# Edge and network stages of a graph network: more gathers ahead, a dense pass in halves, a network turn in a new order

### What is the reference?

```python
h = maximum(layernorm(x), 0)
# first layer
mi = segment_sum(ew * h[src], dst); mo = segment_sum(ew * h[dst], src)
t = concatenate([mi, mo, h], axis=1)              # 192 features
for W, b, g, be in four_layers:                   # 192->64, then 64->64 three times
    t = tanh(layernorm(t @ W + b) * g + be)
x = x + t
h = maximum(layernorm(x), 0)
# second layer: two graph convolutions
for Wf, bf, Ws, bs, gamma, beta in two_layers:
    z = concatenate([h[dst], h[src], edge_attr])
    m = sigmoid(z @ Wf + bf) * softplus(z @ Ws + bs)
    h = relu(batchnorm(segment_sum(m, dst)) * gamma + beta + h)
out = x + h
```

### What was edited?

AHEAD goes from 25 to 31: 48 more gathers are issued before the first scatter, and so 48 fewer between the scatters. In the dense pass VectorE's row sums are made in quarters, two blocks ahead and between the quarters of the normalisation; the centring and the sums of squares are each in two halves. In the network the loop over eight steps is replaced by a turn written out stage by stage. The squares and sums of a block's first layer, and its inverse root, are made during the turn before, with statistics (m_first), semaphores and a scratch tile (blk, free in this stage) of their own, and the first scaling is put ahead of the last layer's.

```diff
-AHEAD = 25
+AHEAD = 31
...
+def inner(l, j, q):
+
+    return Q * (LAYERS - 1) * j + Q * (l - 1) + q + 1
...
+            def layer_root(u, l, j):
+                if exists(j, u):
+                    waits((S[f"m_zss{u}"], inner(l, j, Q - 1)))
+                    inv_std(m_stat[:, u, :, :], S[f"m_rstd{u}"])
+
+            def first_root(u, j):
+                if exists(j, u):
+                    waits((S[f"m_fss{u}"], Q * j + Q))
+                    inv_std(m_first[:, u, :, :], S[f"m_frs{u}"])
+
             def m_turn(j, jp):
                 step.begin(j)
-                for k in range(STEPS):
-                    if unit(k, j):
-                        u, l, jb = unit(k, j)
-                        waits((S[f"m_zss{u}"], nth(l, jb, Q - 1)),)
-                        inv_std(m_stat[:, u, :, :], S[f"m_rstd{u}"])
+                if isinstance(j, int) and j == 0:
+                    first_root(0, 0)
+                    first_root(1, 0)
+                for l in (1, 2):
+                    for u in range(2):
+                        layer_root(u, l, j)
+                for u in range(2):
+                    first_root(u, j + 1)
+                    layer_root(u, 3, j)
...
-            def p_front(m):
-                dve.wait_ge(S[f"p_x{m % 3}"], landed(m // 3, m))
-                step(v.tensor_reduce(out=f_stat[:, 0, :], in_=cols(pre_x[m % 3]), axis=AX.X, op=ALU.add))
-                step(v.tensor_scalar(out=f_stat[:, 0, :], in0=f_stat[:, 0, :], scalar1=1.0 / D, scalar2=None,
+            def x_sums(m, q):
+                if q == 0:
+                    dve.wait_ge(S[f"p_x{m % 3}"], landed(m // 3, m))
+                v.tensor_reduce(out=f_stat[:, 0, q * GC:(q + 1) * GC], in_=cols(pre_x[m % 3][:, q * W:(q + 1) * W]),
+                                axis=AX.X, op=ALU.add).then_inc(S["p_sum"], 1)
+
+            def x_means(m):
+                dve.wait_ge(S["p_sum"], Q * (m + 1))
+                step(v.tensor_scalar(out=f_stat[:, 1, :], in0=f_stat[:, 0, :], scalar1=1.0 / D, scalar2=None,
                                      op0=ALU.mult))
-                v.tensor_tensor(out=cols(pre_x[m % 3]), in0=cols(pre_x[m % 3]), in1=b8(f_stat[:, 0, :]),
+
+            def centre(m, h):
+                part = cols(pre_x[m % 3][:, h * 2 * W:(h + 1) * 2 * W])
+                v.tensor_tensor(out=part, in0=part, in1=b8(f_stat[:, 1, h * 2 * GC:(h + 1) * 2 * GC]),
                                 op=ALU.subtract).then_inc(S["p_xc"], 1)
 
-            def p_back(m):
+            def square_sums(m, h):
                 dve.wait_ge(S["p_sq"], m + 1)
-                v.tensor_reduce(out=f_stat[:, 2, :], in_=cols(pre_sq), axis=AX.X, op=ALU.add)\
+                v.tensor_reduce(out=f_stat[:, 2, h * 2 * GC:(h + 1) * 2 * GC],
+                                in_=cols(pre_sq[:, h * 2 * W:(h + 1) * 2 * W]), axis=AX.X, op=ALU.add)\
                     .then_inc(S["p_ss"], 1)
-                dve.wait_ge(S["p_ss"], m + 1)
+
+            def inv_stds(m):
+                dve.wait_ge(S["p_ss"], 2 * (m + 1))
                 step(v.tensor_scalar(out=f_stat[:, 3, :], in0=f_stat[:, 2, :], scalar1=1.0 / D, scalar2=EPS,
                                      op0=ALU.mult, op1=ALU.add))
                 newton(step, f_stat[:, 3, :], f_stat[:, 4, :], f_stat[:, 5, :])
-                for q in range(Q):
-                    part = cols(pre_x[m % 3][:, q * W:(q + 1) * W])
-                    v.scalar_tensor_tensor(out=part, in0=part, scalar=0.0, in1=b8(f_stat[:, 4, q * GC:(q + 1) * GC]),
-                                           op0=ALU.max, op1=ALU.mult).then_inc(S["p_nrm"], 1)
-
-            p_front(0)
+
+            def normalise(m, q):
+                part = cols(pre_x[m % 3][:, q * W:(q + 1) * W])
+                v.scalar_tensor_tensor(out=part, in0=part, scalar=0.0, in1=b8(f_stat[:, 4, q * GC:(q + 1) * GC]),
+                                       op0=ALU.max, op1=ALU.mult).then_inc(S["p_nrm"], 1)
+
+            for q in range(Q):
+                x_sums(0, q)
+            x_means(0)
+            for h in range(2):
+                centre(0, h)
+            for q in range(Q):
+                x_sums(1, q)
...
-                    p_front(m + 1)
-                p_back(m)
+                    x_means(m + 1)
+                for h in range(2):
+                    if m + 1 < NB:
+                        centre(m + 1, h)
+                    square_sums(m, h)
+                inv_stds(m)
+                for q in range(Q):
+                    normalise(m, q)
+                    if m + 2 < NB:
+                        x_sums(m + 2, q)
...
-            def reduce_sq(u, l, j, q):
-                dve.wait_ge(S[f"m_zsq{u}"], nth(l, j, q))
-                v.tensor_reduce(out=m_stat[:, u, 0, q * GC:(q + 1) * GC], in_=cols(z_sq[u][:, q * W:(q + 1) * W]),
-                                axis=AX.X, op=ALU.add).then_inc(S[f"m_zss{u}"], 1)
+            def row_sums(u, l, j, q):
+                if exists(j, u):
+                    dve.wait_ge(S[f"m_zsq{u}"], inner(l, j, q))
+                    v.tensor_reduce(out=m_stat[:, u, 0, q * GC:(q + 1) * GC],
+                                    in_=cols(z_sq[u][:, q * W:(q + 1) * W]), axis=AX.X, op=ALU.add)\
+                        .then_inc(S[f"m_zss{u}"], 1)
+
+            def first_sums(u, j):
+                if exists(j, u):
+                    for q in range(Q):
+                        dve.wait_ge(S[f"m_fsq{u}"], Q * j + q + 1)
+                        v.tensor_reduce(out=m_first[:, u, 0, q * GC:(q + 1) * GC],
+                                        in_=cols(blk[u][:, q * W:(q + 1) * W]), axis=AX.X, op=ALU.add)\
+                            .then_inc(S[f"m_fss{u}"], 1)
 
             def scale(u, l, j, q):
-                dve.wait_ge(S[f"m_rstd{u}"], LAYERS * j + l + 1)
-                wait(dve, S[f"m_zt{u}"], nth(l, j, q) - Q)
-                z = y_in[u][:, q * W:(q + 1) * W] if l == 0 else psum[4 * u + q][:, :]
-                v.tensor_tensor(out=cols(z_nrm[u][:, q * W:(q + 1) * W]), in0=cols(z),
-                                in1=b8(m_stat[:, u, 3, q * GC:(q + 1) * GC]), op=ALU.mult)\
-                    .then_inc(S[f"m_zn{u}"], 1)
+                if exists(j, u):
+                    if l:
+                        dve.wait_ge(S[f"m_rstd{u}"], (LAYERS - 1) * j + l)
+                    else:
+                        dve.wait_ge(S[f"m_frs{u}"], j + 1)
+                    wait(dve, S[f"m_zt{u}"], nth(l, j, q) - Q)
+                    z = psum[4 * u + q][:, :] if l else y_in[u][:, q * W:(q + 1) * W]
+                    stat = m_stat if l else m_first
+                    v.tensor_tensor(out=cols(z_nrm[u][:, q * W:(q + 1) * W]), in0=cols(z),
+                                    in1=b8(stat[:, u, 3, q * GC:(q + 1) * GC]), op=ALU.mult)\
+                        .then_inc(S[f"m_zn{u}"], 1)
+
+            def add_input(u, j, jp):
+                if exists(j, u):
+                    dve.wait_ge(S[f"m_x{u}{jp}"], 8 * j - 8 * jp + final(j, u))
+                    for q in range(Q):
+                        c = slice(q * W, (q + 1) * W)
+                        dve.wait_ge(S[f"m_back{u}"], Q * j + q + 1)
+                        v.tensor_tensor(out=x_in[jp][u][:, c], in0=psum[4 * u + q][:, :],
+                                        in1=x_in[jp][u][:, c], op=ALU.add).then_inc(S[f"m_out{u}"], 1)
 
             def m_turn(j, jp):
-                for k in range(STEPS):
-                    u, l, _ = due(k, j)
-                    this, before = unit(k, j), unit(k - 1, j)
+                for q in range(Q):
+                    scale(0, 0, j, q)
+                add_input(0, j - 1, 1 - jp)
+                for q in range(Q):
+                    scale(1, 3, j - 1, q)
+                for q in range(Q):
+                    row_sums(0, 1, j, q)
+                    scale(1, 0, j, q)
+                add_input(1, j - 1, 1 - jp)
+                for l in (1, 2):
                     for q in range(Q):
-                        if this and l:
-                            reduce_sq(*this, q)
-                        if before:
-                            scale(*before, q)
-                    if l == 0 and exists(j - 1, u):
-                        for q in range(Q):
-                            c = slice(q * W, (q + 1) * W)
-                            dve.wait_ge(S[f"m_back{u}"], Q * (j - 1) + q + 1)
-                            if q == 0:
-                                dve.wait_ge(S[f"m_x{u}{1 - jp}"], 8 * j + 8 * jp - 16 + final(j - 1, u))
-                            v.tensor_tensor(out=x_in[1 - jp][u][:, c], in0=psum[4 * u + q][:, :],
-                                            in1=x_in[1 - jp][u][:, c], op=ALU.add).then_inc(S[f"m_out{u}"], 1)
-                    soon = coming(k + 1, j)
-                    if soon:
-                        for q in range(Q):
-                            reduce_sq(*soon, q)
-
-            for q in range(Q):
-                reduce_sq(0, 0, 0, q)
```

(167 more changed lines are left out.)

### What does the profiler show before the change?

How to read it: one execution, slowest core, us unless ns; L and a number is a source line. 1 busy time by engine, 2 the same in 40 slices (tenths; PEclk the granted TensorE clock), 3 DMA queues, 4 the chain that set the end, 5 groups by cost and what they waited for, 6 DMA issues and landing times. The chain is left out here.

```text
span 4407.5 us, 51435 instructions
## 1 busy us (share of the span) xinstructions
PE 2912.8 (66%) x14356; PEld 1956.0 (44%) x14356; DVE 2891.9 (66%) x5737; ACT 1509.5 (34%) x2642; POOL 2838.6 (64%) x3177
## 2 busy tenths in 40 slices
PE   5785444444444888888755565555678877876788
PEld 4562222222222666667644444444544444443622
DVE  8988766666663766766645555444277777777477
ACT  4551111111112666666533333333234444343200
POOL 7756888888885333333367777777678888877100
PEclk8887667677766999999965555555777777777877
DMA  4542222222224434434212222222634444454699
GB/s 171 194 169 18 19 19 19 19 19 19 19 19 121 151 143 179 174 127 171 121 34 36 36 38 36 36 36 36 241 116 131 126 130 127 118 168 140 245 403 394
DMA packets 237998, 497.65 MB, mean 113 GB/s; under 512 B 146096, under 2 KB 146608, under 8 KB 204848
## 3 DMA queue, kind: packets, MB, share of 16 engines
q1 hardware_dynamic: 86536, 431.71, 25.7%
q0 software_dynamic: 150528, 64.35, 13.6%
q10 hardware_dynamic: 808, 0.17, 0.0%
HBM read 302.23 MB, written 193.83 MB: 113 GB/s over the span
## 5 line engine op out<-in xcount | busy, mean ns | idle before, releaser
L648 POOL DMA_INDIRECT agg_tab<-v_buf,to_i x392 | 660.7, 1685 | 158.0 <-issue 135.0
L564 POOL DMA_INDIRECT y_tab<-v_buf,to_i x392 | 635.7, 1622 | 183.6 <-issue 126.2
L1325 PE MATMUL bank<-blk,e_buf 128*64 128x512 f32 x784 | 288.4, 900 | 533.3 <-DVE e_buf L811 533.3
L1081 ACT ACTIVATE v_buf<-bank 128x256 f32<-128x256 f32 (+1 forms) x296 | 134.1, 455 | 1107.9 <-DMA agg_tab<-v_buf,to_i 382.7
L558 POOL DMA_INDIRECT area<-in_x,end_i x392 | 435.4, 1111 | 120.3 <-issue 108.2
L641 POOL DMA_INDIRECT area<-agg_tab,end_i x392 | 421.2, 1074 | 121.4 <-issue 112.6
L641 POOL DMA_INDIRECT area<-x_tab,end_i x392 | 384.1, 980 | 130.2 <-issue 105.7
L829 DVE TENSOR_REDUCE m_stat<-area 128x8 f32<-128x512 f32 x400 | 266.1, 681 | 295.7 <-ACT area L1149 286.7
L1287 PE MATMUL bank<-ident,area 128*128 128x128 f32 x2000 | 291.4, 297 | 187.2 <-DVE area L836 187.1
L1325 PEld LDWEIGHTS bank<-blk,e_buf 128*64 128x64 f32 x784 | 87.0, 203 | 699.4 <-issue 640.5
L599 POOL TENSOR_SCALAR m_stat<-m_stat 128x32 f32<-128x32 f32 (+1 forms) x400 | 95.7, 239 | 467.9 <-DVE m_stat L829 399.3
(11 more groups left out here) (210 smaller groups left out, 6354.5 us busy)
## 6 DMA issues: line engine op xcount, KB each, us to landing
agg_tab<-wide SPq DMA_DIRECT2D x52, 992.0 KB, 12.2
area<-y_tab SPq DMA_DIRECT2D x48, 1024.0 KB, 7.7
y_tab<-wide SPq DMA_DIRECT2D x24, 1024.0 KB, 4.1
area<-in_x SPq DMA_DIRECT2D x24, 1024.0 KB, 8.2
x_tab<-area SPq DMA_DIRECT2D x24, 1024.0 KB, 4.3
blk<-x_tab SPq DMA_DIRECT2D x48, 512.0 KB, 3.6
blk<-agg_tab SPq DMA_DIRECT2D x48, 512.0 KB
y_tab<-wide SPq DMA_DIRECT2D x48, 512.0 KB, 2.8
```

What stands on the lines that cost most here:

```text
L564: g.indirect_dma_start(out=y_tab[:, :], out_offset=bass.IndirectOffsetOnAxis(ap=to_i[:, e, t:t + 1], axis=0), in_=vals[:, t // GT % 2, t % ...
L648: g.indirect_dma_start(out=agg_tab[i][:, :], out_offset=bass.IndirectOffsetOnAxis(ap=to_i[:, 0, t:t + 1], axis=0), in_=vals[:, (i * EG + t ...
L1325: last = t_.matmul(psum[2 + h][e * D:(e + 1) * D, 0:4 * P], hw[:, b, 2 * h + k, 1 - e, :], a_same[h][:, 2 * e + k, :], start=k == 0, stop= ...
```

### How fast was the old version?

| what | value |
|---|---|
| time, median of 3 | 4416.93 us (4400.78 to 4417.94) |
| profiled execution | 4409.59 us, span 4407.5 us |
| PE / DVE / ACT / POOL busy | 66% / 66% / 34% / 64% of the span |
| 80 to 160 us (dense pass), of 80 us | PE 63.87, DVE 76.92, ACT 43.25, POOL 63.85 |
| 700 to 800 us (edge stage), of 100 us | PE 42.28, DVE 66.07, ACT 12.99, POOL 82.32 |
| 1600 to 1800 us (network), of 200 us | PE 171.74, DVE 137.45, ACT 125.24, POOL 73.93 |
| granted TensorE clock, the same three | 0.83, 0.74, 0.97 |

### Did it help?

Change in run time: -0.79%.

The changed kernel took 4377.35 us (median of 4, 4370.84 to 4380.28) beside 4412.82 us for the kernel before on the same chip: a ratio of 0.9921, 95% interval 0.9896 to 0.9947, some 35 us less. The forecast, 4352 us, was 65 us less. The profiled execution has a span of 4378.2 us.

The account below looks back on a forecast made before the run. Three stages were bounded by different engines: VectorE in the dense pass, GpSimd in the edge stage, TensorE in the network. From 4417 us, 13 us net (edge stage) and 52 us (network) came off: 4352 us, range 4312 to 4392.

Parts of the forecast that it names:

- The step on the dense pass: Dense pass: VectorE's halves and quarters add about 0.5 us a block; it may end 10 us later, still behind the gathers.
- The gathers ahead of the scatters: Dense pass: 48 more gathers at 1.3 to 1.4 us end about 368 us, so scatters start some 18 us later.
- The edge stage: GpSimd's edge stage: 48 gathers leave, 62 us; waits for earlier scatters leave a gain of 31 us, 13 net.
- The network: Network stage, bounded by TensorE: the new order gives back most seam waits, 4 us a turn, 13 turns: 52 us.
- a cost of the first sums: Network turn: first squares and sums, now inside layer steps, cost up to 1.5 us twice.
- The reading of the waits: Network: of TensorE's 9.5 us idle a turn before transposes, about 5.6 us lie at the turn's seam.
- The way to the other side: First sums stall VectorE 2.7 us in both steps, scatter pairs stay 10.2 us: about 4435 us; slower by over 0.5%: 0.04.

### Why was the prediction right in its direction and too far in its size?

The time fell by 35 us where 65 us were forecast, inside the range. Two gains of the forecast kind are there, and one cost was called hidden that was not. The sizes were off both ways: the gathers gave 25 us where 13 us were forecast and the network 26 us where 52 us were, and these two errors partly cancel. That the kernel without the rewritten pass took 4351.51 us, so near the forecast 4352 us, is therefore in part luck.

- **The main cause of the outcome.** Two parts gain and one gives back. With the 48 gathers alone the kernel took 4381.67 us beside 4406.77 us (25 us less), with the new network turn alone 4380.55 us (26 us less), with both and the old dense pass 4351.51 us (55 us less). With the rewritten dense pass as well, which is the changed kernel, it was 35 us less (4377.35 us beside 4412.82 us, ratio 0.9921 against 0.9873). The rewritten pass costs about 21 us, because its sums two blocks ahead wait for loads of x.
- **The step on the dense pass failed.** The prediction had the pass end at most 10 us later and hidden behind the gathers. It ended 34 us later, and the first scatter came at 387.20 us, 32 us after the last gather, not about 368 us. It counted VectorE's instructions, and that count was right: with quarters and halves kept but the sums one block ahead, the pass ended 9.7 us later and the time was 4350.92 us, as with the old pass. Even there the cost was not hidden behind the gathers, as forecast: the gathers ended sooner, at 347.8 us, and the first scatter waited 14.65 us for edge values, but still started at 362.42 us. The prediction overlooked what the sums of block m + 2 need. There are three tiles for x; the tile of block m + 2 is free only when block m - 1 is transposed, and the load that follows is not there when VectorE asks for it in block m. VectorE waited about 1.3 us a block, 30.1 us in all, against 4.5 us before.
- **The gathers ahead of the scatters: right with the old pass.** They were forecast to end about 368 us, with scatters at once; with the old pass the first scatter came at 366.54 us, no wait before it. In the changed kernel they ended at 355 us, 13 us sooner than forecast, since its centrings in halves stretch them less.
- **The edge stage: right in mechanism, small in size.** The prediction gave 31 us of the 62 us that 48 gathers take, the rest turning into waits for earlier scatters. The stage got 38 us shorter in the changed kernel (1025 to 987 us) and 41 us with the gathers alone, and a pair with one gather waited 0.84 us more than an issue takes, as forecast (0.85 us). Net of the later start the gathers alone brought the last scatter 26 us forward, twice the 13 us forecast. The pairs of the two traces, sorted by their gathers, show where. Before, 78 pairs had two gathers (10.41 us each), 12 had three (11.71 us) and 7 none (9.6 us); with 48 gathers moved ahead 54 have two (10.30 us), 36 one (9.86 us), 7 none (9.6 us). The 36 pairs that lose one of two gathers give 20 us and not 16, and the two-gather pairs are each 0.1 us shorter, 5 us in all. The 12 pairs that had three give 17 us, about as forecast.
- **The network: right place, half the size.** The prediction took 4 us a turn, 52 us in all: 5.6 us of waits at the seam, less a cost of the first sums. The reading of the waits held: they were 2.7 and 2.8 us, 5.5 us a turn. But a turn got only 2.1 us shorter (64.91 to 62.85 us), and the new turn alone took 26 us off the time. Without the first layer's statistics in it the turn takes 59.76 us, so the new order without them gives 5.2 us and the statistics take 3.1 us back. (The 5.2 us hold what the left-out work cost in the old order too; the two were not parted.) The mis-sized term is this cost, which was said to be up to 1.5 us twice but stands in the forecast 4 us at about half of that: it measured 1.0 us in each of two layer steps, and 1.1 us at the seam, where the last layer's root comes late, which the prediction did not have at all.
- **The way to the other side** (first sums stalling the turn for all its gain, and a later start as pure loss) did not come true, but both of its halves were partly there: 3.1 of 5.2 us a turn, and a start 36 us later, which used up almost all of the stage's 38 us.

### What carries over to other kernels?

Work that is moved one block further ahead also asks for its input one block sooner: with a ring of three tiles, look at when the tile is released and loaded before counting the instructions. A cost is hidden only up to the slack behind it; here some 10 us more in the pass was free and 34 us was not. A stage's length read from one trace can hold a turn that the code doesn't explain (70.15 us beside 64.9 us here): compare it with another trace of the same code before taking a difference from it. Work put into the idle time of one engine in a step still stands ahead of what that engine does next: time its inputs, and follow every engine that it uses, the slow one at the seam above all.

### What did the runs show of the hardware?

In the changed kernel one GpSimd instruction of the last layer's root takes 2.37 to 2.38 us in all eleven full turns, where the same instruction takes 0.22 us elsewhere. GpSimd's timeline, and VectorE's beside it:

```profile
1629.99 0.22 POOL L585 TENSOR_SCALAR m_first<-m_first 128x32 int32<-128x32 int32 x1 [0.19 <-POOL m_first L585]
...
1634.25 2.38 POOL L585 TENSOR_SCALAR m_stat<-m_stat 128x32 int32<-128x32 int32 x1 [0.19 <-POOL m_stat L585]
```
```profile
1634.06 2.48 DVE L877 TENSOR_TENSOR area<-area,m_first 128x512 f32<-128x512 f32 x4
1636.47 2.47 DVE L887 TENSOR_TENSOR area<-bank,area 128x512 f32<-128x512 f32 x4
...
1640.31 2.48 DVE L877 TENSOR_TENSOR area<-bank,m_stat 128x512 f32<-128x512 f32 x4 [1.37 <-POOL m_stat L588]
```
It ends (1636.63 us) as VectorE's four scalings with both inputs in SBUF end (1636.54 us), and runs on unhindered beside the additions, which have one input in PSUM. With scalings and additions in turn the instruction took 0.59 us. The Trainium skill, page "SBUF — State Buffer", section "Who interferes with whom", says that a VectorE instruction with two SBUF inputs contends with a GpSimd instruction that reads SBUF; this trace agrees, with 2.38 us against 0.22 us. A row of four does not always shut one instruction out for all four: without the first statistics it took 0.67 us beside the same four scalings, and the three after it took 1.64 us together instead of 0.79 us, so the root lost some 1.3 us to them and not 2.2 us. Why the two differ was not settled.

The gathers that GpSimd issues in the dense pass are stretched too. GpSimd's and VectorE's timelines of the changed kernel:

```profile
309.37 1.78 POOL L544 DMA_INDIRECT area<-in_x,end_i  x1 [0.30 <-issue]
311.45 1.95 POOL L544 DMA_INDIRECT area<-in_x,end_i  x1 [0.30 <-issue]
313.71 0.95 POOL L544 DMA_INDIRECT area<-in_x,end_i  x1 [0.30 <-issue]
```
```profile
309.11 1.22 DVE L722 TENSOR_TENSOR blk<-blk,f_stat 128x1024 f32<-128x1024 f32 x1
...
311.38 1.22 DVE L722 TENSOR_TENSOR blk<-blk,f_stat 128x1024 f32<-128x1024 f32 x1
```
A gather that starts during a centring (both inputs in SBUF) takes 1.78 or 1.95 us here, its neighbours 0.95 us. From 60 us to the end of the pass the 41 gathers that start in a centring of a half take 1.11 to 1.96 us, mean 1.6 us, and the 67 that start in one of the row sums, which have one input, 0.94 or 0.95 us. In the kernel before, a centring is one instruction of 2.29 us, and the 20 gathers that start in it take 2.52 to 2.54 us. So the pitch of the gathers depends on what VectorE does beside them, and the centrings in halves made the gathers end sooner.
